# Patch embedding in the preparation: order of its input's read and place of the next batch's embedding

### What is the reference?

```python
# x: (4, 64, 128, 64) = B, C, T, V; padded by 8 at its end
patches = xp[:, :, idx, :]                        # N = 16 patches of 16 steps
patches = jnp.transpose(patches, (0, 4, 2, 3, 1)) # B, V, N, step, C
xf = jnp.fft.rfft(patches, axis=-2, norm='ortho')
x_emb = jnp.concatenate([x_real, x_imag], axis=-1) @ W.T
h = x_emb.reshape(B, V * N, -1)                   # 1024 tokens, variable first
h = jnp.concatenate([h, txt], axis=1)             # 1536 tokens of 64
h = h + attention(layernorm(h))                   # its own layernorm, q, k, v, relative positions
h = h + product_key_memory(layernorm(h))          # top-k, gathers, causal attention
```

### What was edited?

The embedding's moving data is taken as [patch, variable] with the variable innermost, the order in which it lies, and the columns of a PSUM bank are 8 patches of 64 variables. ScalarE's copy to `embT` puts them back into variable-first order. The embedding becomes a function `embed(b)`: batch 0's is issued ahead of the loop, and that of batch b + 1 behind the token transposes of batch b, ahead of the transposes that wait for the normalization. It waits for its input and for `tok_kept`, not for `k_kept`. TensorE's loop over batches is written out where it was a hardware loop.

```diff
-            with pe.Fori(0, B // 2) as i:
-                for par in range(2):
-                    b = i * 2 + par
-                    pe.wait_ge(x_in[par], i * 48 + 48)
-                    pe.wait_ge(k_kept, b + 1)
-                    pe.wait_ge(tok_kept, b + 1)
-                    xv = xin[par].rearrange("k (n p v) -> k p v n", p=STRIDE, v=V)
-                    vs = BANK // NPATCH
-                    for p in range(STRIDE):
-                        for k in range(V // vs):
-                            last = pe.matmul(ps[0:D, k * BANK:(k + 1) * BANK], wtok[:, p, :], xv[:, p, k * vs:(k + 1) * vs, :],
-                                             start=(p == 0), stop=(p == STRIDE - 1))
-                    last.then_inc(emb_made, 1)
+            def embed(b):
+                par = b % 2
+                pe.wait_ge(x_in[par], b // 2 * 48 + 48)
+                pe.wait_ge(tok_kept, b + 1)
+                xv = xin[par].rearrange("k (n p v) -> k p n v", p=STRIDE, v=V)
+                ns = BANK // V
+                for p in range(STRIDE):
+                    for k in range(NPATCH // ns):
+                        last = pe.matmul(ps[0:D, k * BANK:(k + 1) * BANK], wtok[:, p, :], xv[:, p, k * ns:(k + 1) * ns, :],
+                                         start=(p == 0), stop=(p == STRIDE - 1))
+                last.then_inc(emb_made, 1)
+            embed(0)
+            for b in range(B):
+                pe.wait_ge(emb_kept, b + 1)
+                ... token transposes, tok_made
+                if b + 1 < B:
+                    embed(b + 1)
+                pe.wait_ge(v_kept, b + 1)
+                pe.wait_ge(ln_made, b + 1)
+                ... transposes, k and v products as before
...
-                act.activation(embT, ps[0:D, 0:NTOK * P], ACT.Copy).then_inc(emb_kept, 1)
+                act.activation(embT.rearrange("d (v n) -> d v n", n=NPATCH), ps[0:D, 0:NTOK * P].rearrange("d (n v) -> d v n", v=V), ACT.Copy).then_inc(emb_kept, 1)
```

More of the change, by code:

```diff
@@ new lines, in _ @@
+            embed(0)
+            for b in range(B):
+                pe.wait_ge(emb_kept, b + 1)
+                stand(pe)
+                for k in range(NTOK):
+                    last = pe.transpose(ps[:, k * D:(k + 1) * D], embT[:, k * P:(k + 1) * P], ident[0:D, 0:D])
+                last.then_inc(tok_made, 1)
+                if b + 1 < B:
+                    embed(b + 1)
+                pe.wait_ge(v_kept, b + 1)
+                pe.wait_ge(ln_made, b + 1)
+                stand(pe)
+                for k in range(NT):
+                    last = pe.transpose(ps[0:D, (2 + k // 4) * BANK + (k % 4) * P:(2 + k // 4) * BANK + (k % 4 + 1) * P],
+                                        ln_n[:, k, :], ident[:])
+                last.then_inc(xT_made, 1)
+                pe.wait_ge(xT_kept, b + 1)
+                for c in range(3):
+                    last = pe.matmul(ps[:, (5 + c) * BANK:(6 + c) * BANK], wk2[:], xTs[:, c * BANK:(c + 1) * BANK],
+                                     start=True, stop=True)
+                last.then_inc(k_made, 1)
+                for k in range(NT):
+                    last = pe.matmul(ps[:, 2 * BANK + k * D:2 * BANK + (k + 1) * D], xTs[:, k * P:(k + 1) * P], wv[:],
+                                     start=True, stop=True)
+                last.then_inc(v_made, 1)
```

### Where does the old version spend its time?

The page is one execution under the profiler, slowest core; times in us unless marked ns, Lnnn a source line. Parts: engine busy times, 40 slices in busy tenths (PEclk is TensorE's granted clock), DMA queues, the critical chain, the costliest instruction groups (busy, mean ns, idle before and its releaser), DMA issues.

```text
span 6499.7 us, 150729 instructions
## 1 busy us (share of the span) xinstructions
PE 5079.1 (78%) x47144; PEld 3941.8 (61%) x47144; DVE 4553.4 (70%) x16861; ACT 2764.9 (43%) x8051; POOL 4413.6 (68%) x4629
## 2 busy tenths in 40 slices
PE   4557777888888867788888777788888777778867
PEld 1235666666666656666676566666667666666656
DVE  1357767777776776777777776777777767677752
ACT  0023334444554434444555433444555443444434
POOL 0007777777777677777777677777777677777774
PEclk8768788899998888999999888999999878899978
DMA  5212332332332323233333233332323323323321
GB/s 108 48 27 78 93 95 80 94 95 81 98 95 78 89 81 94 82 92 94 85 94 89 78 94 85 89 93 84 95 80 94 90 80 93 94 80 93 92 78 49
DMA packets 298018, 554.00 MB, mean 85 GB/s; under 512 B 115572, under 2 KB 119668, under 8 KB 296692
## 3 DMA queue, kind: packets, MB, share of 16 engines
q0 software_dynamic: 149024, 308.58, 18.1%
q1 hardware_dynamic: 148214, 235.64, 11.9%
HBM read 535.73 MB, written 8.13 MB: 84 GB/s over the span
## 4 chain that ended last, share of the span: by engine, by line
POOL 44%; PE 22%; issue 18%; DVE 7%; ACT 3%; DVEq 2%; DMA 2%; SPq 0%; POOLq 0%; ACTq 0%
POOL union L508 44%; PE ps L628 4%; PE ps L761 4%; PE ps L656 2%; PE ps L640 2%; PE ps L535 2%; PE ps L746 1%; PE ps L611 1%; PE ps L780 1%; PE ps L624 1%; ACT union L856 1%; DVE rowpart L1094 1%; PE ps L675 1%; ACT union L864 1%; DVEq L1097 1%
## 5 line engine op out<-in xcount | busy, mean ns | idle before, releaser
L508 POOL DMA_INDIRECT union<-in_kv,index x4608 | 4399.9, 955 | 1700.6 <-issue 1629.5
L864 ACT ACTIVATE union<-ps 128x512 f32<-128x512 f32 (+3 forms) x1344 | 676.4, 551 | 1233.8 <-PE ps L640 1229.9
L856 ACT ACTIVATE union<-ps,rowmax 128x512 f32<-128x512 f32 (+3 forms) x1344 | 847.6, 641 | 157.4 <-DVE rowmax L1098 141.3
L1094 DVE TENSOR_REDUCE rowpart<-ps 128x1 f32<-128x512 f32 (+3 forms) x1216 | 728.3, 642 | 211.3 <-PE ps L628 171.5
L640 PEld LDWEIGHTS ps<-ident,union 128*128 128x128 f32 x4800 | 596.7, 148 | 320.0 <-issue 315.9
L761 PE MATMUL ps<-spread,union 128*128 128x128 f32 x6144 | 726.9, 280 | 11.0 <-ACT union L864 6.3
L761 PEld LDWEIGHTS ps<-spread,union 128*128 128x128 f32 x6144 | 714.0, 196 | 16.4 <-issue 12.3
L780 PE MATMUL ps<-union,band 128*32 128x128 f32 x9216 | 377.5, 314 | 421.4 <-DMA union<-in_kv,index 419.9
L640 PE MATMUL ps<-ident,union 128*128 128x128 f32 x4800 | 666.0, 285 | 24.4 <-ACT union L856 13.2
L746 PE MATMUL ps<-union 64*128 64x128 f32 x6144 | 485.3, 300 | 184.6 <-ACT union L864 99.2
L628 PE MATMUL ps<-kT,q2T 128*128 128x512 f32 (+3 forms) x1344 | 617.2, 587 | 2.8 <-ACT union L856 2.8
(11 more groups left out here) (182 smaller groups left out, 7421.8 us busy)
## 6 DMA issues: line engine op xcount, KB each, us to landing
union<-in_kvd SPq DMA_DIRECT2D x768, 256.0 KB
union<-in_kv,index POOLq DMA_INDIRECT x4608
union<-in_x SPq DMA_DIRECT2D x4, 2048.0 KB, 13.1
union<-in_x SPq DMA_DIRECT2D x4, 1920.0 KB, 21.9
rot<-in_c_rot SPq DMA_DIRECT2D x48, 128.0 KB
xt<-xT_scratch SPq DMA_DIRECT2D x48, 32.2 KB
h_scratch<-kT POOLq DMA_DIRECT2D x4, 384.0 KB, 12.8
xT_scratch<-kT POOLq DMA_DIRECT2D x4, 384.0 KB, 3.5
```

What stands on the lines that cost most here:

```text
L508: pool.indirect_dma_start(rows[n % RING][:, s, :], None, a["kv"], bass.IndirectOffsetOnAxis(index[t % 2][:, at:at + 1], 0),).then_inc(gath ...
L856: act.activation(probs[i][:, g * BANK:g * BANK + w], S_ps[:, bank * BANK:bank * BANK + w], ACT.Exp, bias=rowmax[:, i:i + 1], accum_out=tot ...
L864: act.activation(probsT[:, g * BANK:g * BANK + w], bank[:, 0:w], ACT.Copy).then_inc(turned_kept, 1)
L1094: ins = dve.tensor_reduce(rowmax[:, i:i + 1] if len(blocks) == 1 else rowpart[:, i, n:n + 1], S_ps[:, c:c + columns_of(u, g)], AX.X, ALU.m ...
```

### What were the times without the change?

| what | before |
|---|---|
| median of 3 runs | 6504.26 us (6502.01 to 6509.55) |
| profiled execution: its time, its span | 6501.67 us, 6499.7 us |
| busy TensorE / VectorE / ScalarE / GpSimd | 78% / 70% / 43% / 68% |
| mean granted TensorE clock | 0.879 |
| preparation, up to the first load of the walk | 338.5 us |
| chain that ended last: GpSimd, TensorE, issue | 44%, 22%, 18% |

### Did it help?

Change in run time: -1.1%.

The changed kernel took 6431.27 us (median of 4 runs, 6428.48 to 6433.5), against 6503.14 us of the kernel before on the same chips (4 runs, 6495.32 to 6509.55): a ratio of 0.9888, with a 95% interval from 0.9873 to 0.9904. That is 72 us less, by the interval 62 to 83. The prediction was 6440, between 6416 and 6461.

What follows compares the result with a forecast made beforehand. The change was taken to act only in the four batches' preparation, one chain without overlap whose end starts the rest. Saving 22 us three times, 66 us, gives 6504 - 66 = 6438, said as 6440 us, 8 in 10 between 6416 and 6461.

Steps and rivals of the forecast that it cites:

- The embedding fits beside the normalization: Preparation, batches 1 to 3: an embedding read as it lies takes some 16 us, hidden beside the normalization of 20.85 us.
- A staging wait stands in its place: Between v products and next normalization: ScalarE waits for the previous batch's v store, 7.0 us; with two copies 8.3 us.
- 22 us saved, three times: Between v products and next normalization, three rounds: 8.3 us stand where 30.3 stood, 66 us saved in all.
- The first embedding stays exposed; I give it little: Batch 0's embedding, followed by work at half clock: little gain counted; if it gains too, some 12 us more, 6426.
- All of it arrives at the end: The preparation's end starts the rest, so its whole saving of 66 us reaches the kernel's time: 6438 us.
- The strongest way to a slower kernel: Behind the preparation: granted clock falls from 0.88 to 0.83, TensorE's chain share grows about 85 us, time 6523; slower 0.02.

### Why was the prediction right, and by which numbers?

The time fell from 6503 to 6431 us, where 6440 had been forecast. The main cause is that the embedding left the chain: between the v products of one batch and the normalization of the next stood 30.3 us, nearly all of it the embedding of 27.7 us, and in two of three rounds 6.9 us stand there now, which saves 23.3 and 25.8 us. Another 12.5 us are the exposed first embedding, shorter by the order of its read. The sum was close by luck: the first of the three rounds saved some 17 us less than forecast, and the first embedding, for which nothing was counted, gave 12.5 us.

**The embedding fits beside the normalization: right.** The embedding was forecast at about 16 us, the first instructions at half clock, beside 20.85 us of VectorE's normalization. Measured were 13.95, 15.50 and 15.69 us, and TensorE sat idle for 5.1 to 6.0 us behind each. That it fits is the order of the read: with the overlap alone and the strided read kept, each took 27.74 us and outlasted the normalization, and the kernel took 6457 us. The Trainium skill, "SBUF — State Buffer", section "Door 1: The DMA port swizzle (why `[64,N]` ≈ `[32,N]`)", says that consecutive reads within a 16-byte line run at full bandwidth and that each step to a new line costs; the trace agrees as far as it goes, 0.86 us per instruction with a stride of 2,048 bytes and 0.43 with none, both at full clock. What it adds is the condition: at half clock both orders took 0.85 to 0.86 us.

**A staging wait stands in its place: right in kind, a little shorter.** It was forecast that ScalarE would have to wait for the v rows of the batch before to be stored, 8.3 us from the v products to the next normalization. Measured were 6.9 us twice, and 25.0 us once, of which below. The estimate had read the landing off a load of SyncE 7.0 us behind the last v products, but that load is the third that SyncE issues there (in the kernel before the first goes out at 337.34 us, this one at 338.51), and the landing itself takes 4.0 us.

**"22 us saved, three times": the first step that failed.** The first round saved only 5.4 us (66.3 to 60.9), the other two 23.3 and 25.8 us. Nothing in the sum asked what else would be in flight at the new place of the store. The load of x for batch 3 had gone out in the kernel before as VectorE began to normalize, 28 us behind one v store and 36 us ahead of the next; the new order has its trigger, batch 1's token transposes, come right behind batch 0's v products, so that 4 MB of load go out 0.6 us ahead of 384 KB of store, and the store lands after 22.0 us in place of 4.0. The trace of the kernel before had the warning: the h store of the same size, issued 1.1 us behind that load, landed after 21.5 us, with nothing waiting for it. With the load issued only after the v store, the store landed after 4.0 us, the round was 18.0 us shorter and the kernel took 6420 us.

**"The first embedding stays exposed; I give it little": the second step that failed.** It gave 12.5 us (batch 0's normalization starts at 89.1 us where it was 101.6). The prediction took the half clock of the transposes behind it as a sign that the whole embedding ran at half clock, where the order of the read would not matter. But a strided read takes 0.86 us per instruction at either clock, so its duration says nothing about the clock. In the kernel before, the embedding of 27.77 us was followed by eight transposes in 1.10 us; in the kernel with the overlap alone the same strided embedding took 27.75 us, with the same transposes in 0.69 us (the first line is of the kernel before):

```profile
99.75 1.10 PE ps L541 x8
...
99.98 0.69 PE ps L541 x8
```

With the read's order alone changed, the first embedding took 15.37 us and the kernel 6458 us.

**All of it arrives at the end: right, within what can be told.** The preparation got 65.2 us shorter by the two traces, 12.5 + 5.4 + 23.3 + 25.8 and 1.9 lost behind the last normalization, where the k products ran at half clock. The medians differ by 72 us, or by 66 us against the seven later runs of the kernel before. The walk took between 6153 and 6162 us in the five profiles of this study, and nothing in the edits orders them; the 8 us by which the changed kernel's profile is shorter there are taken for that spread, which was argued and not tested.

**The two parts do not add up.** The read's order alone gave 43.9 us of preparation and the overlap alone 42.8 us, together 65.2 us (6458, 6457 and 6431 us of time): both remove time from the same embedding, and an embedding once hidden does not pay for being short, except where it would outlast what hides it.

The strongest way to a slower kernel had been a lower granted clock in the walk. It did not come: the mean was 0.884 after 0.879.

### What carries over to other kernels?

When work moves off the chain, ask what was hidden behind it before, and what its end used to trigger: the place it leaves is filled by the next wait, and transfers that hung on it start at another moment, maybe just ahead of a small urgent one. Give such a bulk load a wait on that store if it has time to spare; here one wait was worth 15.6 us of preparation and, by medians not taken side by side, 11 us of time. The trace before the change can warn of it: look there for a small transfer beside the bulk load that lands late and that nothing waits for. And when a product's moving data can be read in the order in which it lies, put the rearrangement into a copy that is made anyway: here it halved the product at full clock, and ScalarE's rearranging copy took 1.02 us as before.

### What did the runs show of the hardware that had not been expected?

- A store of 384 KB that GpSimd issued 0.6 us behind the start of a 4 MB load from SyncE's queue landed only when the load's second half did: 22.0 us in place of 4.0, and 4.0 again with the load held back. The DMA engines were 85% busy over those 24 us (126 to 150). It was not this store alone: a store of h of the same size, 4.0 us with no load beside it, took 21.5 us beside the same load in the kernel before and 20.9 us in the kernel with the load held back. The Trainium skill, "DMA: Bandwidth & Descriptors", section "Queues, rings and completion order", says that a DMA engine takes turns between its queues packet by packet. By that alone a store of a tenth of the bytes could have landed well before the load; in this trace it did not. What it waited for was not measured.
- The strided read and the clock hide each other: in the kernel before, batch 2's embedding had 0.86 us per instruction at a granted clock of 1.00 and the same, at 203.24 and 204.09 us for two of them, at 0.50:

```profile
202.00:205.00 3.00, 3.00 (x5) 0.66 (x4) 0.51 (x1) 0.00 (x0) 1.06 (x1) 0.50 0.05 12
```

  Only the read as it lies shows the clock in its spacing, and it showed 0.85 us until 74.67 us in the first embedding, where the windows view gives a granted clock of 1.00 (last three columns: PEclk, DMA share, GB/s):

```profile
70.00:74.00 4.00, 3.62 (x5) 1.17 (x6) 0.00 (x0) 0.00 (x0) 0.00 (x0) 1.00 1.09 221
```

  In the changed kernel's embedding of batch 2 the same spacing of 0.85 us, with weight loads of 0.23 us as here, goes with a granted clock of 0.50 (150 to 153 us). And the DMA engines were as busy behind 75 us, when the spacing was 0.43 us, as before it. So the view seems to show 1.00 until the first change that it records, and early in a run the spacing is the better witness; this is inferred from the spacing, not measured otherwise.
- A longer filler beside VectorE can leave the clock up for what follows: behind 27.7 us embeddings that left no pause, the transposes, k and v products took 6.9 us at full clock in two of three rounds; behind embeddings of 14 and 15.5 us and pauses of 6.0 and 5.3 us they took 13.3 and 11.3 us, all or part of it at half clock. In the third round they took 11.1 and 10.9 us: there the clock fell behind the long embedding too, and why is open.
